# Another order of the key blocks, with tail parts amid them, and a late wait of GpSimd

### What is the reference?

```python
# layer 0, with n = 128 * 128 pixels and 4 heads of 32
q, k, v = einsum('bchw,oc->bohw', _gn(x), w_qkv) ...
k = softmax(k, axis=-1)                     # over the pixels
context = einsum('bhdn,bhen->bhde', k, v)
out = einsum('bhde,bhdn->bhen', context, q)
x = x + einsum('bchw,oc->bohw', out, w_out) + b_out
# layer 1
x = x + conv3x3(_gn(x), weight)             # 128 channels to 128, padding 1
```

### Which lines change?

The key stage takes the blocks in the order 0 to 8, 13, 9, 14, 10, 15, 11, 12, so that the turned x of blocks 13 to 15 is at hand earlier, and the high and low parts of blocks 13 and 14 are made after its 11th and 13th block; those of block 15 after the 15th on ScalarE and at the end on VectorE. The moments of head block 11 are summed before the first keys, those of block 12 with the tail parts, and the sums saved by ScalarE and reloaded by TensorE are replaced by a sum that VectorE takes from the bank. The last two gram products write banks of their own. Turns stand between halves of products from the fourth key block on. The first window is made before the first keys. GpSimd's wait for the second padding and the second power stands three operations later in tile 4, and ScalarE's scaling of points is dealt to other places.

```diff
-TAIL_BEFORE, TAIL_AFTER = (0, 8), (8, 9)
-TAIL_LINKS = ((9, 14), (14, 19), (19, 24))
+TAIL_BEFORE, TAIL_AFTER = (0, 6), (6, 12)
+TAIL_LINKS = ((12, 17), (17, 22), (22, 27), (27, 32))
...
-MOMENTS_LATE = (11, 12)
+MOMENTS_LATE = 11
...
-FIRST_WINDOWS = (3, 6, 9)
+KEY_ORDER = (0, 1, 2, 3, 4, 5, 6, 7, 8, 13, 9, 14, 10, 15, 11, 12)
+FIRST_WINDOWS = {4: 1, 7: 2}
+TAILS_AFTER = {10: 0, 12: 1, 14: 2}
 SCALED_KEYS = {0: (1, 0), 2: (1, 1), 3: (1, 2), 4: (2, 0), 6: (2, 1), 8: (2, 2), 9: (3, 0), 11: (3, 1), 12: (3, 2), 13: (4, 0), 15: (4, 1)}
+SCALED_CHAIN = ((4, 2), (5, 0))
 SCALED_HEAD = (2, 6, 11)
 LOWS_BESIDE = {4: (5,), 7: (8,), 8: (10, 11)}
 POWER_BESIDE = 8
-SCALED_BESIDE = {-1: ((4, 2), (5, 0)), 0: ((5, 1),), 2: ((5, 2),), 3: ((6, 0),), 5: ((6, 1),), 7: ((6, 2), (7, 0)), 9: ((7, 1),), 11: ((7, 2),)}
+SCALED_BESIDE = {1: (5, 1), 3: (5, 2), 4: (6, 0), 6: (6, 1), 8: (6, 2), 9: (7, 0), 11: (7, 1), 13: (7, 2)}
...
+        late_parts = placed("late_parts", [CH, 2 * SUB, 2 * CH], points_place + 4 * (HEAD_PLACE * TILE_POINTS + HEAD_SLOTS * 2 * BLOCK + HEAD_COPIES * BLOCK), f32r)
         stage = [placed(f"stage{n}", [CH, QUADS, 4, WIDTH], points_place + 4 * n * TILE_POINTS) for n in range(2)]
...
-        gram_ps = psum[:, 6, 0:GRAM]
+        gram_ps = [psum[:, {BLOCKS - 2: 2, BLOCKS - 1: 4}.get(b, 6), 0:GRAM] for b in range(BLOCKS)]
...
-        def points_signal(t):
-            return pool_step, POOL_STEPS * (t + 1)
+        def points_signal(t, pair=None):
+            return pool_step, POOL_STEPS * t + {None: 8, 0: 6, 1: 3, 2: 8}[pair]
...
+        def head_slot(b):
+            if b + 1 == HEAD_BLOCKS:
+                return late_parts
+            return head_parts[:, SPLIT.index(b) % HEAD_SLOTS]
         def head_part(b, part):
-            return head_parts[:, SPLIT.index(b) % HEAD_SLOTS, :, part * CH:(part + 1) * CH]
+            return head_slot(b)[:, :, part * CH:(part + 1) * CH]
...
                     sp.wait_ge(gram_done, b - TURNED + 1)
-                sp.dma_start(xt[:, b % TURNED, :, :], x_turned[b]).then_inc(turned_loaded[b % TURNED], 16)
+                    if KEY_ORDER[b - TURNED] in SPLIT_TAIL:
+                        sp.wait_ge(tail_low, SPLIT_TAIL.index(KEY_ORDER[b - TURNED]) + 1)
+                sp.dma_start(xt[:, b % TURNED, :, :], x_turned[KEY_ORDER[b]]).then_inc(turned_loaded[b % TURNED], 16)
...
             pe.matmul(stat_ps, gmat[:, :], spreads[:, :], start=True, stop=True).then_inc(group_done, 1)
+            head_moments(MOMENTS_LATE)
...
-                    last = pe.matmul(key_ps[b % KEYS][:, i, :], block_of(b)[:, i * 128:(i + 1) * 128], wk_now[:, :], start=True, stop=True)
+                    last = pe.matmul(key_ps[b % KEYS][:, i, :], block_of(KEY_ORDER[b])[:, i * 128:(i + 1) * 128], wk_now[:, :], start=True, stop=True)
...
                 if b == 1:
-                    pe.wait_ge(cov_kept, 1)
+                    pe.wait_ge(head_kept, 1)
...
-                    if b:
+                    if b == 0:
+                        pe.wait_ge(query_ready, 1)
+                    elif b < BLOCKS - 2:
                         pe.wait_ge(gram_added, b)
-                    else:
-                        pe.wait_ge(query_ready, 1)
...
-                    last = pe.matmul(gram_ps, e_turned[:, b % 2, i, :], xt[:, b % TURNED, i, :], start=(i == 0), stop=(i == 2 * SUB - 1))
+                    last = pe.matmul(gram_ps[b], e_turned[:, b % 2, i, :], xt[:, b % TURNED, i, :], start=(i == 0), stop=(i == 2 * SUB - 1))
...
                     n, i = divmod(at, 2 * SUB)
                     if at == 0:
-                        pe.wait_ge(cov_kept, 1)
-                        pe.matmul(cov_ps, ident[:, :], cov_saved, start=True, stop=False)
-                    if i == 0:
-                        pe.wait_ge(tail_low, n + 1)
-                    parts = tail_parts[:, n, i, :]
-                    last = pe.matmul(cov_ps, parts[:, 0:CH], parts, start=False, stop=(at + 1 == TAIL_LINKS[-1][1]))
+                        pe.wait_ge(*head_ready(HEAD_BLOCKS - 1))
+                    elif i == 0:
+                        pe.wait_ge(tail_low, n)
+                    parts = tail_parts[:, n - 1, i, :] if n else late_parts[:, i, :]
+                    last = pe.matmul(cov_ps, parts[:, 0:CH], parts, start=(at == 0), stop=(at + 1 == TAIL_LINKS[-1][1]))
+                    if at + 1 == 2 * SUB:
+                        last.then_inc(head_summed, 1)
                 if end == TAIL_LINKS[-1][1]:
                     last.then_inc(cov_done, 1)
...
-            for b in MOMENTS_LATE:
-                head_moments(b)
+            turn_part(1)
             key(3, 0, SUB)
-            turn_part(1)
+            turn_max(1)
             key(3, SUB, 2 * SUB)
-            turn_max(1)
+            turn_part(2)
             gram_product(0, 0, SUB + 2)
-            turn_part(2)
+            turn_max(2)
             gram_product(0, SUB + 2, 2 * SUB)
-            key(4, 0, SUB)
-            turn_max(2)
-            key(4, SUB, 2 * SUB)
-            turn_part(3)
-            gram_product(1, 0, SUB)
-            turn_max(3)
-            gram_product(1, SUB, 2 * SUB)
-            for b in range(2, BLOCKS):
-                if b + KEYS < BLOCKS:
-                    key(b + KEYS, 0, SUB)
-                if b + 2 < BLOCKS:
-                    turn_part(b + 2)
-                if b + KEYS < BLOCKS:
-                    key(b + KEYS, SUB, 2 * SUB)
-                if b + 1 == BLOCKS:
-                    pe.wait_ge(row_ready, BLOCKS)
-                    split_tail(*TAIL_BEFORE)
+            for b in range(1, BLOCKS - KEYS):
+                key(b + KEYS, 0, SUB)
+                turn_part(b + 2)
+                key(b + KEYS, SUB, 2 * SUB)
                 gram_product(b, 0, SUB)
-                if b + 2 < BLOCKS:
-                    turn_max(b + 2)
+                turn_max(b + 2)
                 gram_product(b, SUB, 2 * SUB)
+            turn_part(BLOCKS - 1)
+            gram_product(BLOCKS - 3, 0, SUB)
+            turn_max(BLOCKS - 1)
+            gram_product(BLOCKS - 3, SUB, 2 * SUB)
+            pe.wait_ge(row_ready, BLOCKS)
+            split_tail(*TAIL_BEFORE)
+            gram_product(BLOCKS - 2, 0, 2 * SUB)
+            gram_product(BLOCKS - 1, 0, 2 * SUB)
             split_tail(*TAIL_AFTER)
...
-                        act.wait_ge(head_summed, HEAD_BLOCKS - 2 if t == HEAD_PLACE else HEAD_BLOCKS)
+                        act.wait_ge(head_summed, HEAD_BLOCKS - 1 if t < max(PLACES) else HEAD_BLOCKS)
...
                     n = SPLIT.index(b) - HEAD_SLOTS
-                    if n >= 0:
+                    if n >= 0 and b + 1 < HEAD_BLOCKS:
...
                     act.wait_ge(unit_done, max(place_of(t - 2, 2 * pair), place_of(t - 2, 2 * pair + 1)) + 1)
-                elif pair == 0:
+                elif (t, pair) in ((0, 1), (1, 0)):
                     rows_used(act, 2 * WINDOW * t, 2 * WINDOW)
                     if t:
                         act.wait_ge(cov_done, 1)
-                act.wait_ge(*points_signal(t))
+                act.wait_ge(*points_signal(t, pair))
                 act.activation(inner(pair_of(win_hi[t % 2], pair)), pair_of(points_of(t), pair), ACT.Identity).then_inc(win_hi_ready, 1)
             def tail_high_part(n):
-                b = SPLIT_TAIL[n]
+                b = KEY_ORDER.index(SPLIT_TAIL[n])
                 rows_used(act, 2 * WINDOW + 2 * BLOCK * n, 2 * BLOCK)
                 act.wait_ge(turned_loaded[b % TURNED], 16 * (b // TURNED + 1))
                 act.activation(tail_parts[:, n, :, 0:CH], xt[:, b % TURNED, :, 1:GRAM], ACT.Identity).then_inc(tail_high, 1)
             act.wait_ge(weights_loaded, 16)
...
+            high(0, 0)
             act.wait_ge(rstd_ready, 1)
             act.wait_ge(wk_negated, 1)
...
             act.wait_ge(mean_taken, 2)
             act.activation(mean_columns, ident[:, :], ACT.Identity, bias=means[:, 0:1], scale=0.0).then_inc(query_scaled, 1)
             for b in range(BLOCKS):
-                if b:
+                if 0 < b < BLOCKS - 1:
                     exp_block(b - 1)
                 if b == 1:
                     act.wait_ge(query_turned, 1)
                     act.activation(wq_now[:, :], query_ps, ACT.Identity)
                     act.activation(mean_rows, mean_rows_ps, ACT.Identity).then_inc(query_ready, 1)
                     act.activation(wv_sb[:, :], wv_sb[:, :], ACT.Identity, scale=rstd[:, 0:1]).then_inc(value_scaled, 1)
-                    act.wait_ge(head_summed, HEAD_BLOCKS)
-                    act.activation(cov_saved, cov_ps, ACT.Identity).then_inc(cov_kept, 1)
                 take_row(b)
                 if b in SCALED_KEYS:
                     scale_points(*SCALED_KEYS[b])
                 if b in FIRST_WINDOWS:
-                    high(0, FIRST_WINDOWS.index(b))
-                if b - 1 in SPLIT_TAIL:
-                    tail_high_part(SPLIT_TAIL.index(b - 1))
+                    high(0, FIRST_WINDOWS[b])
```

(64 more changed lines are left out.)

### Where does the old version spend its time?

How to read it: one execution, slowest core, us unless ns; L and a number is a source line. 1 busy time by engine, 2 the same in 40 slices (tenths; PEclk the granted TensorE clock), 3 DMA queues, 4 the chain that set the end, 5 groups by cost and what they waited for, 6 DMA issues and landing times.

```text
span 238.7 us, 3768 instructions; the slowest of 8 cores (235.5 to 238.7 us)
## 1 busy us (share of the span) xinstructions
PE 219.3 (92%) x1419; PEld 196.2 (82%) x1419; DVE 193.1 (81%) x266; ACT 114.3 (48%) x198; POOL 152.9 (64%) x91
## 2 busy tenths in 40 slices
PE   7699997999999999479979999998996999999994
PEld 7699996999989899469858877876874777887993
DVE  0699883689798987552568999989999999999754
ACT  2377771576556565371254643394281643331221
POOL 1279988979998999800089999699999950000000
PEclk9999999999999999857999999999997999999999
DMA  5999993024443434400000000400403004214232
GB/s 151 258 330 319 319 325 153 3 90 119 149 140 127 138 131 120 149 0 3 0 0 0 3 0 0 176 4 0 176 0 154 22 0 180 113 63 176 111 155 88
DMA packets 7313, 26.51 MB, mean 111 GB/s; under 512 B 768, under 2 KB 1792, under 8 KB 6400
## 3 DMA queue, kind: packets, MB, share of 16 engines
q1 hardware_dynamic: 6880, 26.09, 32.7%
q10 hardware_dynamic: 416, 0.20, 0.3%
HBM read 17.89 MB, written 8.39 MB: 110 GB/s over the span
## 4 chain that ended last, share of the span: by engine, by line
PE 58%; DVE 26%; issue 6%; ACT 4%; DMA 3%; POOL 1%; DVEq 0%; ACTq 0%
PE psum L449 13%; PE psum L420 11%; DVE win_lo L917 9%; PE psum L604 5%; PE psum L610 5%; PE psum L605 5%; DVE stage L1084 5%; PE psum L374 5%; PE psum L383 4%; PE psum L386 3%; DVE stage L1083 3%; DMA ident<-in_identity 3%; DVE links L887 2%; DVE stage L1100 1%; PE psum L431 1%
## 5 line engine op out<-in xcount | busy, mean ns | idle before, releaser
L604 PE MATMUL psum<-win_hi,wc_hi 128*128 128x512 f32 (+1 forms) x162 | 60.5, 380 | 4.4 <-DVE stage L1100 2.8
L605 PE MATMUL psum<-win_lo,wc_hi 128*128 128x512 f32 (+1 forms) x162 | 59.9, 376 | 0.0
L917 DVE TENSOR_TENSOR win_lo<-points,win_hi 128x1024 fp32r<-128x1024 f32 x24 | 48.1, 2022 | 1.6 <-ACT win_hi L693 0.9
L610 PE MATMUL psum<-win_hi,wc_lo 128*128 128x512 f32 (+1 forms) x162 | 43.4, 377 | 0.0
L604 PEld LDWEIGHTS psum<-win_hi,wc_hi 128*128 128x128 f32 x162 | 30.8, 190 | 11.5 <-issue 5.8
L449 PE MATMUL psum<-space 128*128 128x129 f32 x256 | 36.6, 294 | 1.7 <-issue 1.7
L449 PEld LDWEIGHTS psum<-space 128*128 128x128 f32 x256 | 34.4, 209 | 2.1 <-issue 2.0
L605 PEld LDWEIGHTS psum<-win_lo,wc_hi 128*128 128x128 f32 x162 | 31.0, 191 | 5.9
L610 PEld LDWEIGHTS psum<-win_hi,wc_lo 128*128 128x128 f32 x162 | 29.4, 191 | 6.2
L420 PE MATMUL psum<-wk_now,x_all 128*128 128x128 f32 x256 | 32.8, 275 | 1.7 <-ACT wk_now L705 1.7
L420 PEld LDWEIGHTS psum<-wk_now,x_all 128*128 128x128 f32 x256 | 31.1, 193 | 1.7 <-issue 1.7
(11 more groups left out here) (168 smaller groups left out, 352.0 us busy)
## 6 DMA issues: line engine op xcount, KB each, us to landing
space<-in_x_turned SPq DMA_DIRECT2D x16, 516.0 KB, 3.5
x_all<-in_x SPq DMA_DIRECT2D x15, 512.0 KB, 13.5
out<-stage SPq DMA_DIRECT2D x7, 1024.0 KB, 3.9
base<-in_conv_weights SPq DMA_DIRECT2D x1, 576.0 KB, 17.6
x_all<-in_x SPq DMA_DIRECT2D x2, 256.0 KB, 20.0
out<-stage SPq DMA_DIRECT2D x1, 512.0 KB, 2.6
chain_firsts<-in_chain_weights SPq DMA_DIRECT2D x1, 256.0 KB, 17.3
out<-stage SPq DMA_DIRECT2D x1, 256.0 KB, 2.3
```

The source lines that it names most:

```text
L604: pe.matmul(place, wc_hi[:, i, w], hi, start=(c == 0), stop=False)
L605: pe.matmul(place, wc_hi[:, i, w], lo, start=False, stop=False)
L610: last = pe.matmul(place, wc_lo[:, i, w], win_hi[t % 2][:, i, quads, dx:dx + WIDTH], start=False, stop=(c == KSIZE - 1))
L917: dve.tensor_tensor(lo, pair_of(points_of(t), pair), hi.bitcast(f32), ALU.subtract).then_inc(win_lo_ready, 1)
```

### How long did it take before?

| what | before |
|---|---|
| time, median of 3 runs (lowest to highest) | 241.22 us (241.01 to 241.63) |
| the profiled execution's own time | 240.48 us |
| its span on the slowest core, core 5 | 238.7 us (235.5 to 238.7 us over the cores) |
| PE busy | 219.3 us, 92% |
| DVE busy | 193.1 us, 81% |
| POOL busy | 152.9 us, 64% |
| ACT busy | 114.3 us, 48% |
| mean granted TensorE clock, core 5 and core 2 | 0.971 and 0.993 |

### Did it help?

Change in run time: -6.7%.

The changed kernel takes 225.11 us (median of 4 runs, 224.97 to 225.27) against 241.19 us before (241.01 to 241.63): the ratio is 0.9331, with a 95% interval of 0.9315 to 0.9347, so 16.1 us less. The forecast was 230.6 us with a range of 227.5 to 235.5 us; the gain came out 5.5 us larger. The profiled execution has a span of 223.3 us on core 6, the slowest (221.6 to 223.3 us), and a mean granted clock of 0.998.

The account below looks back on a forecast made before the run. TensorE was taken to set the pace around the change, up to the end of the key stage. From 241.19 us, savings of 9.2 - 0.6 + 2 = 10.6 us gave 230.6 us, range 227.5 to 235.5 us.

Parts of the forecast that it names:

- The gap of 3.25 us and the clock behind it: End of key stage: TensorE's stop goes, 3.2 us less; the clock stays up for the products behind it, 4 us less.
- The rest of the key stage: Key stage: banks for the last products save 1.5 us, late moments 1 us, two splits cost 0.5 us.
- The cost of the two splits amid the blocks: Key stage: two tail-part splits of some 1.4 us each on VectorE amid the blocks cost 0.5 us.
- The longer chain: Folding chain after the key stage: its second moments come after the last tail link, 0.6 us more.
- GpSimd's wait and the scalings: Behind the chain: GpSimd's tile 4 work and ScalarE's point scalings ahead of the first convolution weights come earlier, 2 us less.
- The way to a slower kernel, 243 us: Key stage: splits and windows delay VectorE, new gaps drop the clock for last products and chain; slower by over 0.3%: 0.04.

### Why was the prediction wrong?

The direction was right, but the forecast of 230.6 us (227.5 to 235.5) missed the measured 225.1 us: the gain is 16.1 us where 10.6 us were summed. The main cause of the outcome is that TensorE no longer stands still for VectorE, in two places: at the end of the key stage (9.2 us for the whole stage, with the granted clock that the stop had cost) and in the convolution (1.9 us up to its first product and 5.1 us within it). Two small edits to the kernel before, one VectorE split placed later and GpSimd's wait with ScalarE's scalings placed as in the change, took 229.3 us together, 12.0 of the 16.1 us.

- **The gap of 3.25 us and the clock behind it, 7.2 us forecast (3.2 and 4).** Right in kind, a little too large. With only the split of the tail part moved behind the last running minimum, the kernel took 236.7 us, and the stretch from the first key product to the chain fell from 76.5 to 70.4 us on core 5, that is 6.1 us, and less on the three cores where the clock still fell (71.9 and 72.0 us). A smaller stop, ahead of the product of the block before the last, stayed. The shares can be estimated from cores of one execution: before, the six cores with a dip of some 10 us took 76.3 to 77.1 us and the two with one of 3 to 4 us 74.4 us, and with the split moved a dip of 3 to 4 us cost 1.6 us (72.0 against 70.4 us). On core 5 that gives about 3.7 us for the clock (76.5 less 74.4, and 1.6) and 2.4 us for the stop.
- **The rest of the key stage, 2.0 us forecast net.** The stage as a whole lost 9.2 us, which is the forecast sum for it, but by luck, as one part came out smaller and the other larger: beyond the 6.1 us there are 3.1 us for the late moments, the turns, the order of the blocks and the banks of the last products together. The traces give 1.3 us of it at the start (the first gram product comes 8.7 us behind the first key product, 10.0 us before) and the rest behind the last keys. These were not run one by one. The cost of the two splits amid the blocks, put at 0.5 us, shows as one stop of 0.21 us.
- **The longer chain, 0.6 us more.** Measured: 6.0 to 6.6 us. Right.
- **GpSimd's wait and the scalings, 2 us forecast.** This is the step that failed: it priced only the way to the first product of the convolution, which came out at 1.9 us, and let the convolution itself keep its length. It became 5.1 us shorter (113.3 to 108.2 us), nearly all of the 5.5 us that the forecast lacked. With that part alone in the kernel before, key stage untouched, the convolution took 108.2 us as in the changed kernel, and the kernel 234.5 us against 241.6 us.
- **The way to a slower kernel, 243 us**, had the clock fall again near the end of the key stage. It fell there on no core: all eight take 67.3 or 67.4 us from the first key product to the chain, where they had taken 74.4 to 77.1 us.

How the convolution got shorter can be read, and part of it was tested. Before, VectorE set its length: it is busy 9.0 to 10.0 of every 10 us there up to its last tile, and TensorE runs ahead of it until the next bank is not free. TensorE stood for 1.86 us up to 181.56 us on core 5, until a sum of VectorE had been taken. After, TensorE has no stop within the convolution. The granted clock is not part of the cause: it fell behind that stop on six of eight cores (0.83 over 10 us on core 5) and stayed at 1.00 on cores 2 and 6, and the convolution took 113.3 to 113.6 us with or without the fall. What the low clock cost TensorE there it would have spent waiting for VectorE.

VectorE was ahead earlier after the change. Its first sum of tile 0 stood at 10.8 us behind the first convolution product before (136.2 less 125.4 us) and at 9.1 us after (124.2 less 115.1 us), and the first sum of tile 1 at 28.7 and 24.9 us. With two low parts made twice at the start of the convolution in the changed kernel, VectorE busy for 4.8 us more, the kernel took 4.4 us more; that shows how little room VectorE has, but not that its lag at the start counts rather than its whole work. Undoing one half of the part costs less than undoing both: with GpSimd's wait and the two scalings that hang on it back, the convolution took 0.9 us more (and its start 1.9 us), with ScalarE's later scalings back 2.1 us more, and with both old, as in the kernel before, 5.1 us.

A good part of the time that VectorE lost comes from GpSimd: with GpSimd's wait and its two scalings back, VectorE was busy for 102.0 us in the convolution instead of 99.8 us, with the same operations. Before (core 5, timeline of VectorE, then of GpSimd):

```profile
120.95 3.36 DVE L917 TENSOR_TENSOR win_lo<-points,win_hi 128x1024 fp32r<-128x1024 f32 x1 [0.67 <-POOL rstd L1162]
...
172.71 1.21 DVE L917 TENSOR_TENSOR win_lo<-points,win_hi 128x1024 fp32r<-128x1024 f32 x1
```

```profile
120.88 2.35 POOL L1196 TENSOR_TENSOR points<-x_all 128x1024 f32<-128x1024 f32 x1
```

The same subtraction takes 1.21 us when no operation of GpSimd stands in its way, and 3.36 us when it is issued just behind one of 2.35 us: 2.28 us of that operation were left at 120.95 us, and 1.1 us more is its own time. The Trainium skill, "SBUF — State Buffer", section "SBUF: two separate sides", says that a VectorE operation with two inputs in SBUF and a GpSimd operation that reads SBUF hold a shared port pair by turns, each for its whole length; the trace agrees, to 0.1 us here. With the wait moved, GpSimd resumes with an operation of 1.26 us instead of one of 2.35 us, and VectorE's first subtraction takes 2.28 us instead of 3.36 us. Over the convolution VectorE's busy time fell by 3.5 us (103.34 to 99.83), as it also did with the part alone (99.88), and its idle time by 1.6 us, which make the 5.1 us. ScalarE's order shows in the idle time: with the later scalings back VectorE's busy time was 100.4 us, only 0.5 us up, yet the convolution took 2.1 us more, as VectorE waited 1.5 us more for other engines, 0.9 us of it for ScalarE. How the two act on each other stays open.

### What carries over to other kernels?

When a change gives an engine a head start ahead of a long pipelined stage, do not end the sum at the first instruction of that stage: find the stops inside it, ask which engine makes them, and what its busy and idle time there will be after the change. Count the low clock behind a stop of TensorE only where TensorE sets the pace: in the key stage a dip of 3 to 4 us cost 1.6 us and one of some 10 us about 3.7 us (an estimate from the cores' differences), in the convolution before, where VectorE set the pace, a dip cost nothing. Compare the cores of one execution for this, as some have the dip and some have not. And look for a wait that one engine passes on, as ScalarE's split waited for a turn, VectorE for ScalarE, and TensorE's turn for VectorE: moving one operation of VectorE in the kernel before was worth about 5 us.

### What did the runs show of the hardware?

The granted clock fell to 0.50 (1.2 of 2.4 GHz) behind stops of TensorE much shorter than 3.25 us, and the same stop brought the fall on some cores and not on others. In the kernel with only the split moved all eight cores had the same stop, 1.73 to 1.77 us, at the same place; on two of them the clock fell behind it, on the other six it stayed at 1.00. Behind the stop of 1.85 to 1.90 us in the convolution before, it fell on six of eight cores. In the gap of 3.25 us or right behind it the clock fell on all eight, and came back after 3 to 4 us on two of them and after some 10 us on six. In the changed kernel, with no stop over 1.15 us in the key stage, it fell there on none. The Trainium skill, "TensorE: Matmul & The Clock Gate", section "What's actually happening", names these two states and puts them down to how busy the engine has been; the two levels agree with the rows here.

A VectorE subtraction of 128 by 1024 elements with both inputs in SBUF took 1.21 us undisturbed and 3.36 us when it was issued just behind a GpSimd operation of 2.35 us.
